# Order of gathers and scatters in GpSimd's stream: by halves of an expert instead of whole experts

## The edit

The gathers and the scatters of an expert are split into two calls of four. For every expert e the order becomes: four gathers of expert e+2, four scatters of expert e, the other four gathers, the other four scatters. Each half waits for its own half of the lists and of the scaling; the number of transfers, their sizes and the other engines' programs stay.

```diff
-            def gather(e):
+            def gather(e, half):
                 later(pool, ev.turned, 2 * (e - 1))
                 later(pool, ev.gate_ready, e - 1)
-                for k in range(NT):
-                    if k % HALF == 0:
-                        pool.wait_ge(ev.listed, 2 * e + k // HALF + 1)
+                pool.wait_ge(ev.listed, 2 * e + half + 1)
+                for k in range(HALF * half, HALF * half + HALF):
                     nc.gpsimd.indirect_dma_start(
                         out=t.xg[:, e % 2, k, :], out_offset=None, in_=d.rows_flat,
                         in_offset=bass.IndirectOffsetOnAxis(ap=t.tokens[:, e, k:k + 1], axis=0),
                         ).then_inc(ev.gathered[e % 2], 16)
 
-            def place(e):
-                pool.wait_ge(ev.placing, 2 * e + 2)
-                for k in range(NT):
-                    if k % 4 == 0:
-                        pool.wait_ge(ev.scaled, 2 * e + k // 4 + 1)
+            def place(e, half):
+                pool.wait_ge(ev.placing, 2 * e + half + 1)
+                pool.wait_ge(ev.scaled, 2 * e + half + 1)
+                for k in range(HALF * half, HALF * half + HALF):
                     nc.gpsimd.indirect_dma_start(
                         out=d.sums_flat, out_offset=bass.IndirectOffsetOnAxis(ap=t.sum_rows[:, e, k:k + 1], axis=0),
                         in_=t.y1[:, e % 2, k, :], in_offset=None).then_inc(ev.placed[e % 2], 16)
 
-            gather(0)
-            gather(1)
+            for e in range(2):
+                for half in range(2):
+                    gather(e, half)
             for e in range(E1):
-                if e + 2 < E1:
-                    gather(e + 2)
-                place(e)
+                for half in range(2):
+                    if e + 2 < E1:
+                        gather(e + 2, half)
+                    place(e, half)
```

## The computation

```python
N = B * S                                  # 4096
k = max(MIN_CAPACITY, ceil(N * CAPACITY_FACTOR / E))   # 1024
xt = x.reshape(N, D)
scores = jax.nn.softmax(xt @ Wr, axis=-1)
G, idx = jax.lax.top_k(scores.T, k)
X_in = xt[idx]
h = jax.nn.gelu(jnp.einsum('ekd,edh->ekh', X_in, W1) + b1[:, None, :], approximate=False)
X_e = jnp.einsum('ekh,ehd->ekd', h, W2) + b2[:, None, :]
contrib = (G[..., None] * X_e).reshape(E * k, D)
out = jnp.zeros((N, D), dtype=x.dtype).at[idx.reshape(-1)].add(contrib)
```

## Where the time went without the edit

| | us |
|---|---|
| median of 3 runs | 965.85 |
| profiled execution, its own time | 971.24 |
| its span in the profile | 969.5 |
| GpSimd busy (POOL) | 616.4 (64%) |
| TensorE busy (PE) | 769.2 (79%) |
| VectorE busy (DVE) | 702.7 (72%) |
| 64 gathers, line 1656, mean 1046 ns | 66.9 |
| 64 scatters, line 1666, mean 1135 ns | 72.6 |

### Its profile

One profiled execution on the slowest core, in us unless ns is written; L12 is line 12 of the kernel. 1 busy time (PEld: TensorE's weight loads), 2 busy tenths in 40 slices (PEclk: granted clock), 3 DMA queues, 4 the chain that ended last, 5 costly groups with the idle time before them and its releaser, 6 DMA issues. The chain is left out here.

```text
span 969.5 us, 30695 instructions
## 1 busy us (share of the span) xinstructions
PE 769.2 (79%) x9843; PEld 594.0 (61%) x9843; DVE 702.7 (72%) x2096; ACT 495.9 (51%) x1719; POOL 616.4 (64%) x1114
## 2 busy tenths in 40 slices
PE   3999999999967889349999999999930278888770
PEld 2777777777743666337887777778820146656550
DVE  3788899989885664147888888888869756675334
ACT  2777777777841121037777777877720032342220
POOL 4888666666533577367778777777510176777772
PEclk9999999999986999679999999999975579999895
DMA  6111221121213243033334333433200124665568
GB/s 173 59 69 58 75 73 71 70 73 71 78 62 102 84 117 100 25 115 122 104 125 140 128 107 132 137 115 121 98 15 0 58 55 131 179 189 160 157 173 235
DMA packets 98743, 100.83 MB, mean 104 GB/s; under 512 B 24510, under 2 KB 76076, under 8 KB 98658
## 3 DMA queue, kind: packets, MB, share of 16 engines
q1 hardware_dynamic: 88306, 88.25, 29.3%
q0 software_dynamic: 6656, 9.66, 3.6%
q10 hardware_dynamic: 3696, 1.84, 0.7%
HBM read 60.84 MB, written 44.17 MB: 108 GB/s over the span
## 5 line engine op out<-in xcount | busy, mean ns | idle before, releaser
L557 ACT ACTIVATE P<-bank,mx 128x120 f32<-128x120 f32 x1024 | 276.5, 426 | 25.2 <-DVE mx L846 24.6
L459 PE MATMUL bank<-ident,P 128*120 128x128 f32 x1024 | 166.4, 285 | 22.6 <-ACT P L557 19.8
L846 DVE TENSOR_REDUCE mx<-bank 128x4 f32<-128x480 f32 x256 | 149.8, 647 | 15.9 <-PE bank L446 13.5
L459 PEld LDWEIGHTS bank<-ident,P 128*120 128x120 f32 x1024 | 106.0, 137 | 70.6 <-issue 32.8
L1656 POOL DMA_INDIRECT xg<-token_rows,tokens x64 | 66.9, 1046 | 69.6 <-DVE tokens L1710 50.7
L475 PE MATMUL bank<-PT,Vb 120*32 120x128 f32 x2048 | 105.9, 279 | 0.0
L475 PE MATMUL bank<-PT,headcols 120*32 120x128 f32 x2048 | 102.9, 273 | 0.0
L659 POOL TENSOR_TENSOR Qm<-qf,qmask 128x512 f32<-128x512 f32 x64 | 67.4, 1053 | 33.7 <-ACT qf L541 33.4
L436 PE MATMUL bank<-bp,identr 128*128 128x480 f32 x256 | 87.3, 427 | 0.0
L1666 POOL DMA_INDIRECT expert_sums<-y,sum_rows x64 | 72.6, 1135 | 22.7 <-issue 18.9
L623 POOL TENSOR_SCALAR rs<-mv 128x1 f32<-128x1 f32 x128 | 29.1, 227 | 87.2 <-DVE mv L828 87.1
(11 more groups left out here) (245 smaller groups left out, 1818.8 us busy)
## 6 DMA issues: line engine op xcount, KB each, us to landing
expert_sums<-zeros SPq DMA_DIRECT2D x32, 512.0 KB, 3.4
choice_rows<-zeros SPq DMA_DIRECT2D x32, 384.0 KB, 2.4
yrows<-choice_rows SPq DMA_DIRECT2D x32, 384.0 KB, 3.2
XT<-expert_sums SPq DMA_DIRECT2D x16, 512.0 KB, 6.3
XS<-expert_sums SPq DMA_DIRECT2D x16, 512.0 KB, 6.6
w<-in_w13T SPq DMA_DIRECT2D x8, 704.0 KB, 4.2
token_rows<-payload SPq DMA_DIRECT2D x32, 128.0 KB, 1.7
ctx<-in_ctxT SPq DMA_DIRECT2D x64, 60.0 KB, 2.0
```

Of the source, the lines that this page charges most:

```text
L459: mm = nc.tensor.transpose(TB[r % 2][0:KV, S * j:S * j + S], t.P[:, r, j, :], t.ident[:])
L557: e = nc.scalar.activation(t.P[:, r, j, :], heads(SC[r])[:, j, :], ACT.Exp, bias=t.mx[:, G * r + j:G * r + j + 1], scale=-1.0)
L846: ve.tensor_reduce(t.mx[:, G * r:G * r + G], heads(SC[r]), AX.X, ALU.min).then_inc(ev.mins, 1)
```

## On the chip

Change in run time: +1.1%.

The changed kernel took 980.02 us (median of 10 runs, 973.13 to 983.72), the kernel before in the same comparison 968.44 us (median of 10 runs). The ratio is 1.0113, with a 95% interval of 1.0078 to 1.0149: 1.1% or 10.9 us slower (7.6 to 14.4). The 980.02 us lie outside the range of the prediction, whose upper end was 974.5 us, and the 10.9 us are about three times the 3.7 us that it had added up. Another 2.6 us between forecast and result come from its base, 965.85 us from three runs where ten give 968.44.

What follows compares the result with a forecast made beforehand. The prediction took GpSimd's instruction stream to set the pace from about 790 to 952 us. Start and middle added nothing; the end added 5.1 - 1.4 = 3.7 us to 965.85, giving 969.5; it predicted 969.2 us, range 962.5 to 974.5.

Steps and rivals of the forecast that it cites:

- GpSimd's stream of indirect transfers sets the pace of the second experts: From about 790 to 952 us GpSimd issues transfers about 1.27 us each; TensorE waits 6.95 us before turning expert 7.
- At the start nothing is won or lost: Expert 0's scatters wait for their first scaled half instead of idling before the second; its scaling ends at 810.25 us either way.
- In the middle the gathers are ahead of need: Between start and end, only the gathers of experts 6 and 7 become late; no time cost was given.
- The end: Expert 7's last gathers come 5.1 us later; GpSimd has 1.4 us to spare, so the last scatters start 3.7 us later.
- The way to a clearly slower kernel: Last eight scatters at 2.0 us, not 1.27: 5.6 us more, about 975 us; slower by over 1% had chance 0.10.

## Afterwards

### Why the prediction was wrong

In this part a pair is the four-and-four transfers that the change interleaves: the gathers of expert e+2 with the scatters of expert e. The expert stretch is the time from the moment when VectorE starts to scale expert 0's second half to the end of the last add, 154.9 us before and 165.2 us after.

**GpSimd's stream of indirect transfers sets the pace of the second experts, and TensorE waits for it at the end: right.** Counted from the start of the expert stretch, GpSimd's stream ended 10.2 us later in the profile after, and the last add 10.3 us later. There was a rival: VectorE waited 2.9 us for late sums, made its next list late, and TensorE turned expert 4's rows 4.4 us late. With VectorE's adds moved one expert later in the changed kernel, TensorE turned expert 4 even sooner than before and still waited 5.6 and 4.6 us for the gathers of experts 6 and 7; the kernel stayed 7.8 us slower than before (4.8 to 10.6).

**At the start nothing is won or lost, as the last scatter of an expert keeps its slot: this step failed.** It was checked for expert 0 alone. In the new order GpSimd comes to expert 1's scatters after only four gathers of expert 3, before VectorE has scaled the first half of expert 1, and it stands idle for 2.31 us while four gathers that could fill the time are behind the wait. The old order had all eight gathers ahead of these scatters and did not idle there. The second scatters of expert 0 also start 0.85 us later. The start, forecast at 0, cost 4.1 us (0.9 to 7.3) when only the first two pairs were interleaved; the medians of that comparison are only 2.0 us apart, so its size is less certain than its sign.

**In the middle the gathers are ahead of need: right for the time, not complete.** With the middle three pairs interleaved alone the kernel took 0.8 us more (-2.4 to 4.0). Expert 6's gathers did become late, and the delay was absorbed in TensorE's existing wait for expert 7, which fell from 6.95 to 2.98 us. The forecast looked at the gathers alone and not at the sums, whose late loads made expert 4's turn late in the changed kernel. This is a real wait, but off the path: from expert 1's scatters to those of expert 7 GpSimd is never idle for more than 0.32 us in the trace after, so late lists and turns do not hold it up. It may still cost a little through the adds that lie beside more transfers: with the adds one expert later the stretch was 4.1 us shorter than the changed kernel's.

**The end, four scatters of 1.27 us put ahead of expert 7's last gathers less 1.4 us that GpSimd had to spare, 5.1 - 1.4 = 3.7 us: the mechanism was right, the size too small.** Interleaving only expert 7's gathers with expert 5's scatters cost 7.6 us (4.8 to 10.3), and 6.2 us in its trace's expert stretch. Three terms of the sum were off. The four scatters moved ahead of the last gathers took 6.5 us, since two ran beside VectorE's adds at 1.59 and 1.71 us. The 1.27 us is the pace of undisturbed transfers; over the last 100 transfers of the kernel before, 111.8 us busy and 29.8 us between them, the mean was 1.42 us. The spare time was 1.43 - 0.78 = 0.65 us, not 1.4: 0.78 us pass between the end of a scaling (951.04 in the changed kernel's trace) and the start of the scatter that it releases (951.82), and the forecast counted none of it. And the second-layer products behind expert 7's turn took 4.93 us, 0.57 us more than the 4.36 us of before; the sum had nothing for this. TensorE's granted clock over the 7 us from the start of that turn was 0.70, and 0.77 in the kernel before, after waits of 11.3 and 6.95 us. That the longer wait caused it is not shown: in the trace after, the same products took 5.37 us after a wait of 5.15 us and 4.28 us after one of 5.20 us. With these three the sum gives 6.5 - 0.65 + 0.57 = 6.4 us, close to the 6.2 us of the stretch, but by some luck: in that trace GpSimd also reached expert 7's gathers 1.15 us later, four of them ran 0.6 us shorter, and they landed 0.9 us sooner behind their issue, which nearly cancels.

**The way to a clearly slower kernel, all eight last scatters in the slow form of 2.0 us instead of 1.27, did not come about.** Their instructions sum to 11.8 us after and 11.7 us before: no difference. Its price was misread as well: the 2.0 us are the instruction alone and the 1.27 us hold the gap of 0.30 us, and five of the eight already took over 1.5 us before.

**The main cause.** The kernel is 10.9 us slower because gathers that TensorE already waited for were put behind scatters, and because a wait for VectorE was put into GpSimd's stream ahead of gathers that did not need it. The parts, each measured alone, are 7.6 us for expert 7's gathers with expert 5's scatters, 4.1 us for the first two pairs and 0.8 us for the middle three. Their sum is 12.5 us; that it is 1.6 us more than the 10.9 us of the whole is well within the uncertainty of the parts, about 3 us each. In the trace after, 6.8 us of the 10.2 by which the stream grew are idle time of GpSimd, 2.7 us longer transfers and 0.85 us a later start. How far the longer transfers belong to the change is not settled: with the adds cut to one column of 128, the two orders were 4.6 us apart, but with an interval that holds both 0 and 10, while their expert stretches differ by 7.0 us.

The Trainium skill, SBUF — State Buffer, section "SBUF: two separate sides", says that VectorE and GpSimd share one pair of ports, held by one of them for a whole instruction, and that GpSimd is so unable to write the descriptors of a DMA while VectorE runs an op in a 2-port perf mode. For an op with two SBUF inputs it names a conflict only with a GpSimd op that reads SBUF. The adds here have two SBUF inputs, and the traces show the effect beside them: up to 2.0 us for a transfer beside a 1.23 us add, and 2 instead of 19 long transfers when the adds were cut to one column. By which port they hold it up no run here shows.

### What to carry to other kernels

When one in-order engine issues two kinds of work, ask of each wait that is moved forward what useful work stands behind it: splitting into halves moved a wait ahead of four gathers that were ready to go, and GpSimd idled 2.31 us there. Check every round of the loop for such a wait, the second too, and follow both products of the stream (here gathers and sums). And a delay put in ahead of the consumer that waits already is paid in full (7.6 us for expert 7's gathers), while the same delay in the rounds before can vanish in that wait (0.8 us for those of experts 4 to 6).

### What the runs showed of the hardware

The GpSimd instruction of an indirect transfer mostly takes 0.94 to 1.0 us, and up to 2.0 us beside VectorE's 1.23 us adds. With the adds cut from 1024 to 8 elements for each partition, 2 instead of 19 of the last 100 transfers were over 1.3 us, GpSimd's stream ended 11.4 us sooner (131.5 for 142.9 us), and the old order's kernel was 1.2% faster (0.7 to 1.7%), about what the change under study had cost.

A scatter that GpSimd waits for starts 0.28 us after the end of its scaling for expert 0's second half in the kernel before (810.25 to 810.53 us), where one wait stands ahead of it, and 0.78 to 0.83 us after it where two waits stand ahead, in the changed kernel and in both kernels with small adds. Whether the second wait is the reason was not tried. Four adds that wait for their loads one after another take 7.3 us (850.68 to 857.97) instead of 4.62, and so meet more transfers than four adds in one piece.

TensorE's granted clock over the wait ahead of expert 7 and just behind it, in the run with only the last pair by halves (columns: stretch, its length, busy time of PE, PEld, DVE, ACT and POOL, granted clock, DMA share, GB/s):

```profile
896.00:912.00 16.00, 15.11 (x88) 11.09 (x88) 4.69 (x6) 6.58 (x10) 12.12 (x13) 1.00 0.52 141
912.00:923.00 11.00, 0.00 (x0) 0.00 (x0) 4.23 (x6) 0.00 (x0) 8.87 (x8) 0.73 0.55 157
923.00:930.00 7.00, 7.00 (x42) 6.76 (x43) 0.27 (x1) 1.20 (x2) 5.48 (x6) 0.70 0.25 68
930.00:945.00 15.00, 13.70 (x80) 9.92 (x78) 3.86 (x7) 5.50 (x8) 7.53 (x9) 1.00 0.94 260
```

The granted clock is full up to the wait, 0.73 in the mean over the wait, 0.70 over the first 7 us of resumed work, and full again from 930 us on: a mean of 0.70 of 2.4 GHz lies between the two levels, 1.2 and 2.4 GHz. The turn of eight products took 1.97 us there, and 1.06 us for expert 5 in the kernel before at full clock.
